# Decoder layer: cross-attention projects k one step earlier, evacuates and sends it ahead of q, and shares its front banks another way

### What is the reference?

```python
x = _layernorm(x + _L0_attn_ref(x, ...))
x = _layernorm(x + _L0_xattn_ref(x, ctx_1024, ...))   # the part that changes
x = _layernorm(x + _L0_ffn_ref(x, ...))

def _L0_xattn_ref(query, key_value, wq, bq, wk, bk, wv, bv, wo, bo):
    q = query.reshape(b, sq, h, d)
    kv = key_value.reshape(b, skv, h, d)
    qh = jnp.einsum('bshd,hed->bshe', q, wq) + bq
    kh = jnp.einsum('bthd,hed->bthe', kv, wk) + bk
    vh = jnp.einsum('bthd,hed->bthe', kv, wv) + bv
    scores = jnp.einsum('bshd,bthd->bhst', qh, kh) / jnp.sqrt(d)
    attn = jax.nn.softmax(scores, axis=-1)
    ctx = jnp.einsum('bhst,bthd->bshd', attn, vh)
    return ctx.reshape(b, sq, e) @ wo.T + bo
```

### What was edited?

The k projection is of `ahead` instead of `new` and stands at the end of TensorE's step, before the last product with v, into `f_bank[1]` instead of `f_bank[0]`. ScalarE and VectorE evacuate k at the head of the next step, and its second part is made before q is evacuated; q's second part is made after the `ot` copy instead of before it. `ot` on TensorE stands behind one more scores unit. GpSimd makes k's third part first, then the residual with the bias, then q's third part. SyncE sends k's three parts between the loads and the stores of the step, the load of `xb` behind them, and q's parts after that. The semaphore counts follow the new order.

```diff
@@ -549,10 +549,10 @@
 
 
 
-CROSS_PE = """x s s e x2t tok q s s e e ot s k s e wo s pv s e v e pv e pv nm e pv"""
-CROSS_ACT = """raw x e x2t q e p2q e ot k e p2k e e e ln nm e xo"""
-CROSS_DVE = """raw s s peak tok s s q s k s y s s bn v newton"""
-CROSS_POOL = """resid p3q p3k neg"""
+CROSS_PE = """x s s e x2t tok q s s e e s ot s e wo s pv s e v e pv e pv nm e k pv"""
+CROSS_ACT = """k raw x e x2t p2k q e e ot p2q e e e e ln nm e xo"""
+CROSS_DVE = """raw k s s peak tok s s q s s y s s bn v newton"""
+CROSS_POOL = """p3k resid p3q neg"""
 
 
 def run_stages(engine, n_batches, step, first=-2):
@@ -696,16 +696,20 @@
                     sp.dma_start(to, part[i][p][:].rearrange("r b c -> r (b c)")).then_inc(placed[i][b.slot], 16)
 
             def step(ahead, new, front, attend, end, last):
+                if new is not None:
+                    b = new
+                    lone_wait(sp, ready, n_const, (p1_ready, b.count(2, 1)), (st_done, b.count(units, -2 * units)))
+                    place(b, 1, 0)
                 if ahead is not None:
                     a = ahead
                     lone_wait(sp, ready, n_const, (x_done, a.count(1, -2)))
                     sp.dma_start(xin[a.slot][:], x_in[a.n].rearrange("(p t) e -> p t e", t=qt)).then_inc(x_loaded[a.slot], 16)
+                if new is not None:
+                    lone_wait(sp, ready, n_const, (p2_ready, b.count(2, 1)))
+                    place(b, 1, 1)
+                if ahead is not None:
                     lone_wait(sp, ready, n_const, (v_done, a.count(1, -2)))
                     sp.dma_start(cT[a.slot][:], cT_in[a.n]).then_inc(c_loaded[a.slot], 16)
-                if attend is not None:
-                    b = attend
-                    lone_wait(sp, ready, n_const, (y_ready, b.count(1, -2)))
-                    sp.dma_start(xb[b.slot][:], x_in[b.n].rearrange("(p t) e -> p t e", t=qt)).then_inc(xb_loaded[b.slot], 16)
                 if last is not None:
                     o = last
                     lone_wait(sp, ready, n_const, (xo_ready, o.count(2, 2)))
@@ -713,19 +717,19 @@
                     lone_wait(sp, ready, n_const, (x2T_ready, o.count(1, 1)))
                     sp.dma_start(xT_out[o.n], x2T[o.slot][:]).then_inc(xT_stored[o.slot], 16)
                 if new is not None:
-                    b = new
-                    lone_wait(sp, ready, n_const, (p1_ready, b.count(2, 1)), (st_done, b.count(units, -2 * units)))
+                    lone_wait(sp, ready, n_const, (p3_ready, b.count(2, 1)))
+                    place(b, 1, 2)
+                if attend is not None:
+                    at = attend
+                    lone_wait(sp, ready, n_const, (y_ready, at.count(1, -2)))
+                    sp.dma_start(xb[at.slot][:], x_in[at.n].rearrange("(p t) e -> p t e", t=qt)).then_inc(xb_loaded[at.slot], 16)
+                if new is not None:
+                    lone_wait(sp, ready, n_const, (p1_ready, b.count(2, 2)))
                     place(b, 0, 0)
-                    lone_wait(sp, ready, n_const, (p2_ready, b.count(2, 1)))
+                    lone_wait(sp, ready, n_const, (p2_ready, b.count(2, 2)))
                     place(b, 0, 1)
-                    lone_wait(sp, ready, n_const, (p1_ready, b.count(2, 2)))
-                    place(b, 1, 0)
-                    lone_wait(sp, ready, n_const, (p3_ready, b.count(2, 1)))
+                    lone_wait(sp, ready, n_const, (p3_ready, b.count(2, 2)))
                     place(b, 0, 2)
-                    lone_wait(sp, ready, n_const, (p2_ready, b.count(2, 2)))
-                    place(b, 1, 1)
-                    lone_wait(sp, ready, n_const, (p3_ready, b.count(2, 2)))
-                    place(b, 1, 2)
                 if front is not None:
                     f = front
                     lone_wait(sp, ready, n_const, (nmT_ready, f.count(1, 1)))
@@ -757,7 +761,7 @@
                                                 b_o[:].unsqueeze(1).broadcast_to([P, qt, d]), ALU.add).then_inc(resid_ready, 1)
                     elif kind in ("p3q", "p3k") and new is not None:
                         f = ("p3q", "p3k").index(kind)
-                        pool.wait_ge(p2_ready, new.count(2, f + 1))
+                        pool.wait_ge(p2_ready, new.count(2, 2 - f))
                         nc.gpsimd.tensor_tensor(part[f][2][:], rest[f][:], part[f][1][:], ALU.subtract).then_inc(p3_ready, 1)
                     elif kind == "neg" and front is not None:
                         b = front
@@ -823,7 +827,6 @@
                     if kind == "x" and new is not None:
                         b = new
                         pe.wait_ge(x_loaded[b.slot], (b.turn + 1) * 16)
-                        wait(pe, r1_ready, b.count(4, 0))
                         wait(pe, nmT_ready, b.count(1, -1))
                         for k in range(dk):
                             for t in range(qt):
@@ -836,20 +839,20 @@
                         if last_b is not None:
                             pe.wait_ge(x2T_ready, last_b.count(1, 1))
                         else:
-                            wait(pe, v_ready, b.count(1, 0))
+                            pe.wait_ge(r1_ready, b.count(4, 2))
                         for k in range(dk):
                             last = nc.tensor.matmul(f_bank[1][:, k * sq:(k + 1) * sq], w_q[:, k, :], xT[:, k, :], start=True, stop=True)
                         last.then_inc(q_done, 1)
-                    elif kind == "k" and new is not None:
-                        b = new
-                        pe.wait_ge(c_loaded[b.slot], (b.turn + 1) * 16)
-                        pe.wait_ge(xT_ready, b.count(1, 1))
+                    elif kind == "k" and ahead is not None:
+                        a = ahead
+                        pe.wait_ge(c_loaded[a.slot], (a.turn + 1) * 16)
+                        wait(pe, v_ready, a.count(1, 0))
                         for k in range(dk):
-                            last = nc.tensor.matmul(f_bank[0][:, k * skv:(k + 1) * skv], w_k[:, k, :], cT[b.slot][:, k, :], start=True, stop=True)
+                            last = nc.tensor.matmul(f_bank[1][:, k * skv:(k + 1) * skv], w_k[:, k, :], cT[a.slot][:, k, :], start=True, stop=True)
                         last.then_inc(k_done, 1)
                     elif kind == "v" and new is not None:
                         b = new
-                        pe.wait_ge(r1_ready, b.count(4, 2))
+                        pe.wait_ge(r1_ready, b.count(4, 4))
                         for k in range(dk):
                             last = nc.tensor.matmul(f_bank[1][0:skv, k * P:(k + 1) * P], cT[b.slot][:, k, :], w_v[:, k, :], start=True, stop=True)
                         last.then_inc(v_done, 1)
@@ -858,7 +861,7 @@
                     elif kind == "nm" and front is not None:
                         b = front
                         if new is not None:
-                            lone_wait(pe, ready, n_const, (nm_step, b.count(4, 4)), (r1_ready, new.count(4, 4)))
+                            lone_wait(pe, ready, n_const, (nm_step, b.count(4, 4)), (xT_ready, new.count(1, 1)))
                         else:
                             lone_wait(pe, ready, n_const, (nm_step, b.count(4, 4)), (nmT_ready, b.count(1, 0)))
                         for t in range(qt):
@@ -892,7 +895,10 @@
                     elif kind == "x2t" and last_b is not None:
                         o = last_b
                         pe.wait_ge(xo_ready, o.count(2, 2))
-                        wait(pe, v_ready, new.count(1, 0) if new is not None else nb)
+                        if new is not None:
+                            pe.wait_ge(r1_ready, new.count(4, 2))
+                        else:
+                            wait(pe, v_ready, nb)
                         wait(pe, x2T_ready, o.count(1, 0))
                         for k in range(dk):
                             for t in range(qt):
@@ -900,7 +906,7 @@
                                                            xo[o.slot][:, t, k * P:(k + 1) * P], ident_f[:])
                         last.then_inc(x2t_done, 1)
 
-            run_stages(pe, nb, step)
+            run_stages(pe, nb, step, -3)
 
         @block.scalar
         def _(act):
@@ -919,12 +925,12 @@
 
                         wait(act, placed[f][(b.slot + 2) % 3], (b.turn + (1 if b.slot else 0)) * n_placed)
                         for k in range(dk):
-                            ins = nc.scalar.activation(part[f][0][:, k, :], f_bank[1 - f][:, k * width[f]:(k + 1) * width[f]], ACT.Identity,
+                            ins = nc.scalar.activation(part[f][0][:, k, :], f_bank[1][:, k * width[f]:(k + 1) * width[f]], ACT.Identity,
                                                        bias=b_qk[:, 2 * f + k:2 * f + k + 1], scale=1.0)
                         ins.then_inc(p1_ready, 1)
                     elif kind in ("p2q", "p2k") and new is not None:
                         f = ("p2q", "p2k").index(kind)
```

(8 more changed lines are left out.)

### What did one profiled run look like?

The page is one execution under the profiler, slowest core; times in us unless marked ns, Lnnn a source line. Parts: engine busy times, 40 slices in busy tenths (PEclk is TensorE's granted clock), DMA queues, the critical chain, the costliest instruction groups (busy, mean ns, idle before and its releaser), DMA issues. The chain is left out here.

```text
span 3575.2 us, 78955 instructions
## 1 busy us (share of the span) xinstructions
PE 3169.6 (89%) x23890; PEld 2209.4 (62%) x23890; DVE 2236.1 (63%) x5294; ACT 1872.1 (52%) x3587; POOL 757.3 (21%) x1022
## 2 busy tenths in 40 slices
PE   5999999999999999997678888888888579899998
PEld 3666666666666666664455566656655334488887
DVE  3556565656565656554466666666666478767776
ACT  2545454545444444443466666665665358644444
POOL 3111111111111111111222222222222034311111
PEclk8999999999999999998799999999999789999999
DMA  6666666656565656562778888888888358745554
GB/s 85 99 97 94 95 95 94 97 92 98 91 100 91 99 92 98 92 97 45 117 144 140 135 140 139 138 135 137 141 138 135 80 219 304 284 163 200 179 201 142
DMA packets 392915, 461.37 MB, mean 129 GB/s; under 512 B 94736, under 2 KB 310928, under 8 KB 392848
## 3 DMA queue, kind: packets, MB, share of 16 engines
q1 hardware_dynamic: 392848, 460.53, 65.2%
HBM read 163.59 MB, written 117.44 MB: 79 GB/s over the span
## 5 line engine op out<-in xcount | busy, mean ns | idle before, releaser
L334 PE MATMUL bank<-mask,ident_b 128*128 128x512 bf16 (+2 forms) x1792 | 658.5, 371 | 64.3 <-DVE negmax L497 40.1
L444 ACT ACTIVATE probs<-bank 128x512 f32<-128x512 f32 (+2 forms) x896 | 509.7, 570 | 376.3 <-PE bank L338 369.9
L497 DVE TENSOR_REDUCE negmax<-bank 128x2 f32<-128x512 f32 (+2 forms) x896 | 561.9, 651 | 104.8 <-PE bank L338 104.2
L1430 PE MATMUL bank_f<-w2q,hq 128*128 128x256 f32 x2048 | 444.3, 380 | 8.8 <-ACT hq L1445 8.8
L933 ACT ACTIVATE probs<-bank 120x512 f32<-120x512 f32 x512 | 304.4, 597 | 243.5 <-PE bank L803 242.7
L1430 PEld LDWEIGHTS bank_f<-w2q,hq 128*128 128x128 f32 x2048 | 390.5, 191 | 62.6 <-ACT hq L1445 9.1
L995 DVE TENSOR_REDUCE negmax<-bank 128x4 f32<-128x480 f32 x512 | 316.7, 650 | 137.4 <-PE bank L792 134.3
L338 PE MATMUL bank<-kst,qst 96*128 96x256 bf16 (+1 forms) x2048 | 333.3, 254 | 0.0
L338 PE MATMUL bank<-qst,kst 99*128 99x256 bf16 (+1 forms) x2048 | 332.3, 253 | 0.0
L334 PEld LDWEIGHTS bank<-mask,ident_b 128*128 128x128 bf16 x1792 | 172.9, 96 | 213.1 <-DVE negmax L497 118.4
L319 PE MATMUL bank<-xT,w_qk 128*128 128x260 f32 x1024 | 270.0, 387 | 20.9 <-DVE bank L473 20.8
(11 more groups left out here) (174 smaller groups left out, 5203.1 us busy)
## 6 DMA issues: line engine op xcount, KB each, us to landing
hidden_scratch<-hid SPq DMA_DIRECT2D x96, 512.0 KB, 2.6
back<-hidden_scratch SPq DMA_DIRECT2D x96, 512.0 KB, 5.2
qst<-part0q SPq DMA_DIRECT2D x192, 130.0 KB, 3.8
kst<-part0k SPq DMA_DIRECT2D x192, 130.0 KB, 4.0
qst<-part0q SPq DMA_DIRECT2D x192, 128.0 KB, 3.8
xT<-in_xT SPq DMA_DIRECT2D x64, 260.0 KB, 2.8
qst<-part1q SPq DMA_DIRECT2D x128, 130.0 KB, 5.0
kst<-part1k SPq DMA_DIRECT2D x128, 130.0 KB, 5.2
```

What stands on the lines that cost most here:

```text
L334: nc.tensor.matmul(bank[:, 0:nh * cols], ident_b[:], (mask0, mask1)[t][:, 0:nh, :], start=True, stop=False, skip_group_check=True)
L444: nc.scalar.activation(probs[u][:], e_bank[i % 2][:, 0:nh * cols], ACT.Exp, scale=float(dh) ** -0.5).then_inc(probs_ready, 1)
L497: nc.vector.tensor_reduce(negmax[:, t, h0:h0 + nh], s_bank[i % 2][:, 0:nh * cols].rearrange("p (h k) -> p h k", k=cols), AX.X, ALU.max, ne ...
L1430: last = nc.tensor.matmul(banks[2 + c.parity][:, t * d:(t + 1) * d], hq[j % 2][:, i, t * P:(t + 1) * P], w2q[:, 2 * j + i, :], start=(j + ...
```

### How fast was the old version?

| | us |
|---|---|
| median of 3 runs | 3578.37 (3572.5 to 3580.01) |
| the profiled execution, its own time | 3577.24 |
| span of its trace | 3575.2 |
| TensorE busy (matmul) | 3169.6 (89%) |
| VectorE busy | 2236.1 (63%) |
| ScalarE busy | 1872.1 (52%) |
| GpSimd busy | 757.3 (21%) |

### What did the forecast say?

It took TensorE's 1.5 us wait for oT as binding: 1.3 us over 64 batches make 83 us (3495 us), of which the load of xb leaves 0.6 to 1.3 us a step. Forecast 3527 us, range 3480 to 3600.

### Did it help?

The kernel needs nearly the same time, 0.2% more.

The changed kernel took 3585.30 us (median of 20 runs) against 3578.63 us before (20 runs): a ratio of 1.002 with a 95% interval of 1.0011 to 1.0029, so about 7 us slower. The trace of the profiled execution has a span of 3580.0 us.

What follows compares the result with a forecast made beforehand.

Steps and rivals of the forecast that it cites:

- The gain at oT: Cross-attention: the oT copy before the output projection can start about 1.3 us earlier; over 64 batches 83 us, or 3495 us.
- The load of xb: Cross-attention: issued at about 2213, it makes the residual sum wait; 0.6 to 1.3 us a step of the gain remain.
- The queue: DMA queue: k's six transfers (360 KB, 3.1 us) stand before xb, which lands at an estimated 2217.0 to 2217.6.
- The strongest way to a slower time: Mixed transfers in one queue land xb over 1 us later; loop through norm, k and xb 0.4 us longer: 3604 us.
- The clock: Cross-attention: the clock of 0.53 at 2212 could rise if TensorE waits less; nothing was put on it.

### Why was the prediction wrong?

The forecast was 3527 us, faster by about 50 us; measured was 3585.3 us against 3578.6 us. The main cause is GpSimd's order with the late load of xb in it. The load now leaves behind k's parts and both stores, GpSimd waits for it to add the bias, and behind that sum stand q's third part and the split of the row maxima. TensorE waits 2.2 us a step (112.8 us in 1000 us of trace) before transposing those maxima. With GpSimd's sum of xb and bias moved behind the maxima, and nothing else, the changed kernel took 3512.0 us; with the load alone moved forward it took 3500.3 us.

Point by point:

- **The gain at oT.** It was said that oT, the copy before the output projection, could start 1.3 us earlier, and this was counted as time off the step. The size was right: TensorE's wait for oT fell from 84.1 to 14.0 us in 1000 us, about 1.2 us a step. That it comes off the step by itself was wrong. With q's second part moved behind oT in the kernel before, and nothing else, that kernel took 3607.8 us, 31 us slower: TensorE waited for k's last part instead (41.7 us became 119.0 us), and 2 of 63 steps ran at full clock where 25 did before. The reading took the longest wait for the binding one. A shorter wait at the head of the step, 0.8 us for k's last part, closed the loop. With the whole change and either repair of the load of xb, the gain against the kernel before was 67 or 78 us, near the 83 us first counted; how much of it is oT's and how much comes from sending k first, no run separates.
- **The load of xb.** The danger was seen in the right transfer and given the wrong consumer; this is the step that failed. The prediction let VectorE's residual sum of the same step wait for xb and put 0.6 to 1.3 us a step as what would remain of the gain. But that sum takes the xb loaded one step earlier, and in the trace it ran at 2206.60, before this step's sum of xb and bias began at 2208.31. What waited was the work that stands behind the sum of xb and bias on GpSimd: q's third part, 4.5 us after its input was ready, and the maxima, 2.2 us after theirs. The profile before held the signs: the sum with the bias sat 8.04 us waiting for its load, and in the order of GpSimd's words q's third part and the maxima came after it. The Trainium skill, "PSUM — Partial Sum Buffer", section "Engine vs sequencer instructions", states that the queues of ScalarE, VectorE and GpSimd are strictly first in, first out. The trace agrees for GpSimd: the split of the maxima starts at 2210.65, right behind q's third part, with their data ready since 2208.42.
- **The queue.** The prediction feared k's small transfers ahead of xb and estimated its landing 4.0 to 4.6 us after an issue at about 2213. Measured was a median of 3.3 us from issue to landing, after 3.5 us before. The lateness is that of the issue, not of the transfer.
- **The strongest way to a slower time** named this load, with 3604 us, by the same wrong consumer and by a transfer that lands late. It put the loss at 25 us where 7 us were measured, and its mechanism was not the one that acted.
- **The clock.** Nothing was put on it. The granted clock of the whole run was 0.948 after and 0.958 before, the opposite of the hoped-for rise; with the sum moved back on GpSimd it was 0.962, with the load moved forward 0.968. It is not what set the changed kernel's step. There the 42 steps with a mean grant of about 0.90 have a median of 17.1 us, and the four consecutive steps at full clock in the middle of the stage took 16.6 to 17.1 us, as against 16.05 us before the change. But it carries much of what a repair gives back. With the sum moved back 34 of 63 steps ran at full clock, with the load moved forward 44, against 11 with the change; the steps at about 0.90 still took 16.9 us in both.

In the changed kernel the waits form a closed loop: the transposes of the finished output (x2T) on TensorE, their copy, k's second part on ScalarE, SyncE's sends of k with the stores between them, the load of xb, GpSimd's three pieces of work, the maxima's transposes, their DMA, the next scores, and x2T again. From one load of xb in the trace, at 2205.00, to the next, at 2222.03, this loop is 17.0 us long. In most steps TensorE runs at half clock behind the wait for the maxima, and its own work then takes the place of the maxima's DMA in the loop: from the maxima's transposes to those of x2T it is 4.34 us in the step at full clock (2211.96 to 2216.30, with 1.12 us of waiting for that DMA) and 4.34 us in one at half clock there (2005.70 to 2010.04, with no wait). So the loop holds the step at about 17 us at either clock, and most of what was gained at oT, at k's last part and at the last exponentials (145 us in 1000 us) is spent waiting at the maxima (112.8 us).

### What carries over to other kernels?

When a transfer or an operation is moved, look up which batch's consumer uses it, and then what stands behind it on its own engine: in a strict order an operation that nobody needs yet still delays all that follows, so the one that waits for the longest load goes last. The longest regular wait of the busiest engine need not be the one that sets the step; follow the loop of releasers round to the same instruction of the next step before counting a gain. Price a repair by what becomes the next wait, and by what the clock does behind it: here 2.2 us a step came free, and by the length of the stage (1075.1 us, against 1010.6 and 990.8 us with the two repairs, over 63 steps) 1.0 to 1.3 us were kept.

### What did the runs show of the hardware?

The same traffic took less of the DMA engines when k's small pieces were sent ahead of q's and not among them. Columns: packets, MB, share of 16 engines, from 1700 to 2700 us. Before:

```profile
q1 hardware_dynamic: 148476, 136.47, 80.6%
```

After:

```profile
q1 hardware_dynamic: 146714, 134.55, 60.7%
```

The median landing of k's first part fell from 4.5 to 2.4 us. The two repaired kernels, which also send k first, moved 144.5 and 146.4 MB in such a stretch at 69.6% and 71.4%; the kernel before with only its oT earlier moved 132.0 MB at 78.8%. A busy share of 0.8 was thus not what these bytes need in any order. Why a packet takes longer in the mixed stretch, and which of the changed positions does it, was not tried.

In the kernel before, steps of the same work differ in length with the granted clock: 25 of 63 ran at full clock, with a median of 16.05 us. The rows are three consecutive steps (length; busy of PE, PEld, DVE, ACT, POOL; clock, DMA share, GB/s):

```profile
2201.78:2219.56 17.78, 14.71 (x130) 10.96 (x131) 11.26 (x29) 10.46 (x23) 4.24 (x8) 0.90 0.81 134
2219.56:2236.93 17.37, 14.49 (x126) 10.77 (x122) 11.26 (x29) 10.58 (x23) 4.04 (x7) 0.90 0.79 135
2236.93:2252.98 16.05, 12.89 (x122) 9.11 (x114) 11.26 (x29) 10.30 (x23) 3.84 (x7) 1.00 0.85 145
```

After, a step of the common kind, and one of the four at full clock in the middle of the stage (the other seven lie among its first eight and last five steps):

```profile
2017.43:2034.47 17.04, 14.48 (x126) 10.21 (x122) 11.64 (x30) 10.42 (x23) 3.95 (x7) 0.90 0.59 142
...
2206.60:2223.69 17.09, 13.37 (x130) 9.39 (x131) 11.32 (x30) 10.16 (x23) 3.96 (x7) 1.00 0.61 139
```

Before, two of three steps had a stretch at half clock (a mean grant of 0.53 in the microsecond from 2211.50 of that trace) and were 1.3 to 1.7 us longer than the third. After, 52 of 63 steps were below full clock, against 38 before, but the common ones are only 0.1 us longer than the four at full clock, as another loop sets the step. The half clock follows the new wait: in 44 of the 49 steps between 1860 and 2700 us the grant was 1.00 up to the wait before the maxima's transposes and at half behind it. Such a step in microseconds, with the wait from 2003.55 to 2005.70:

```profile
2004.00:2005.00 1.00, 0.00 (x0) 0.00 (x0) 0.90 (x4) 0.00 (x0) 0.88 (x3) 1.00 1.10 120
...
2006.00:2007.00 1.00, 1.00 (x6) 1.00 (x6) 0.00 (x0) 0.82 (x2) 0.00 (x0) 0.51 0.57 91
```

In the other five the wait (1.2 to 2.2 us) was followed by no fall. The Trainium skill, "TensorE: Matmul & The Clock Gate", section "What's actually happening", names two states, 1.2 and 2.4 GHz; the trace agrees, with granted values of 0.5 and 1 of full speed and nothing between.
